# Moving an attention step's output product ahead of the transposes and the second scores

### What is the reference?

```python
x = x + 0.5 * ffn(layernorm(x))      # x: 2 x 512 x 512, float32; ffn with LoRA, hidden 1376
x = x + attn(layernorm(x))
x = x + 0.5 * ffn(layernorm(x))

def attn(hidden):                    # 32 heads, 128 + 64 wide, latent rank 64, causal
    ...
    probs = softmax(where(causal, (qf @ kf.T) * scale, min))
    o = probs @ v
    return o.transpose(0, 2, 1, 3).reshape(b, s, H * VD) @ Wo
```

### What was edited?

On TensorE the output product stands directly behind the first scores, ahead of the first transposes. ScalarE copies the first and second turned groups one after the other and takes the second exponentials behind them. VectorE adds the output product between the first and the second row maxima, and two of its normalizations stand behind the second row maxima.

```diff
@@ TensorE
                     for n in range(3):
                         if u < UNITS:
                             scores(u, n)
-                        if n == 1 and out_of(u) is not None:
+                        if n == 0 and out_of(u) is not None:
                             out_product(out_of(u))
                         turn_probs(u - 2, n)
@@ ScalarE
                 for u in STEPS:
-                    probs_turned(u - 2, 0)
                     if u < UNITS:
                         exponentials(u, 0)
+                    probs_turned(u - 2, 0)
+                    probs_turned(u - 2, 1)
+                    if u < UNITS:
                         exponentials(u, 1)
-                    probs_turned(u - 2, 1)
                     probs_turned(u - 2, 2)
                     if u < UNITS:
                         exponentials(u, 2)
@@ VectorE
                     if u < UNITS:
                         row_max(u, 0)
-                        row_max(u, 1)
-                    if u in (UNITS - 3, UNITS - 1, UNITS):
+                    if u == UNITS:
                         normalize(u - 1)
                     if out_of(u) is not None:
                         add_out(out_of(u))
+                    if u < UNITS:
+                        row_max(u, 1)
+                    if u in (UNITS - 3, UNITS - 1):
+                        normalize(u - 1)
                     if u < UNITS:
                         row_max(u, 2)
```

### Where does the old version spend its time?

One profiled execution on the slowest core, in us unless ns is written; L12 is line 12 of the kernel. 1 busy time (PEld: TensorE's weight loads), 2 busy tenths in 40 slices (PEclk: granted clock), 3 DMA queues, 4 the chain that ended last, 5 costly groups with the idle time before them and its releaser, 6 DMA issues.

```text
span 889.5 us, 13305 instructions
## 1 busy us (share of the span) xinstructions
PE 876.2 (98%) x4747; PEld 706.7 (79%) x4747; DVE 549.3 (62%) x1463; ACT 473.8 (53%) x1188; POOL 238.5 (27%) x286
## 2 busy tenths in 40 slices
PE   8999999999998999999999999999999999999998
PEld 8788888888876878787878777787877788888886
DVE  7877463444788677777777777777776721232222
ACT  4333223335698778788788888887876200010000
POOL 3003022140325443534344434434340130000000
PEclk9999999999999899999999999999999999999999
DMA  9985311100201011101110111000015910000001
GB/s 312 353 347 213 142 31 51 57 1 0 75 12 64 21 49 48 43 6 49 48 48 1 48 49 49 13 36 27 28 68 226 427 61 1 0 35 14 1 1 47
DMA packets 17938, 69.00 MB, mean 78 GB/s; under 512 B 2128, under 2 KB 4336, under 8 KB 15056
## 3 DMA queue, kind: packets, MB, share of 16 engines
q1 hardware_dynamic: 17360, 67.08, 20.3%
q10 hardware_dynamic: 512, 1.07, 0.4%
HBM read 48.74 MB, written 19.40 MB: 77 GB/s over the span
## 4 chain that ended last, share of the span: by engine, by line
PE 91%; DVE 4%; ACT 3%; issue 1%; DMA 1%; POOL 0%; SPq 0%; ACTq 0%; POOLq 0%
PE bank L678 27%; PE bank L691 13%; PE bank L911 13%; PE bank L983 9%; PE bank L956 7%; PE bank L935 7%; PE bank L866 2%; PE bank L867 2%; PE bank L868 2%; PE bank L846 2%; PE bank L869 2%; PE bank L870 2%; PE bank L835 1%; PE bank L745 1%; DVE stat L1460 1%; DVE PR L1715 1%
## 5 line engine op out<-in xcount | busy, mean ns | idle before, releaser
L678 PE MATMUL bank<-XT,W 128*128 128x512 f32 x1056 | 251.1, 391 | 1.1 <-ACT XT L1132 0.8
L678 PEld LDWEIGHTS bank<-XT,W 128*128 128x128 f32 x1056 | 196.5, 188 | 42.5 <-issue 1.0
L1288 ACT ACTIVATE PR<-PR,low 128x512 f32<-128x512 f32 (+3 forms) x256 | 142.5, 558 | 54.9 <-DVE low L1704 54.4
L560 POOL TENSOR_TENSOR QF<-QF,SB 64x512 f32<-64x512 f32 x64 | 82.1, 1282 | 238.7 <-DVE SB L1688 236.2
L1158 ACT ACTIVATE S<-bank 128x512 f32<-128x512 f32 x44 | 26.3, 598 | 194.3 <-PE bank L678 194.3
L1704 DVE CUSTOM_DVE_ANT_0 PR<-bank,mask 128x512 f32<-128x512 f32 (+3 forms) x256 | 116.1, 485 | 21.6 <-PE bank L911 18.9
L1529 DVE TENSOR_TENSOR H<-bank,S 128x512 f32<-128x512 f32 x44 | 30.3, 689 | 150.2 <-PE bank L678 150.0
L691 PE MATMUL bank<-W,HH 128*128 128x512 f32 x352 | 109.6, 392 | 1.4 <-issue 1.4
L935 PE MATMUL bank<-ident,PR 128*128 128x128 f32 x640 | 101.6, 275 | 4.3 <-DVE PR L1715 4.0
L1299 ACT COPY PT<-bank 128x512 f32<-128x512 f32 (+1 forms) x192 | 93.6, 512 | 21.7 <-PE bank L935 21.0
L983 PE MATMUL bank<-WVO,OT 128*128 128x512 f32 x384 | 102.2, 403 | 0.0
(11 more groups left out here) (146 smaller groups left out, 1224.2 us busy)
## 6 DMA issues: line engine op xcount, KB each, us to landing
w_scratch<-W SPq DMA_DIRECT2D x11, 1536.0 KB, 7.3
W<-w_scratch SPq DMA_DIRECT2D x11, 1536.0 KB, 9.8
PV<-in_pair_v SPq DMA_DIRECT2D x16, 576.0 KB, 3.8
WF<-in_ffn_w SPq DMA_DIRECT2D x10, 768.0 KB, 13.8
PQ<-in_pair_q SPq DMA_DIRECT2D x16, 448.0 KB, 4.4
WF<-in_lora_j SPq DMA_DIRECT2D x10, 144.0 KB, 12.5
xres<-in_x SPq DMA_DIRECT2D x4, 256.0 KB, 5.5
xres<-in_x SPq DMA_DIRECT2D x1, 1024.0 KB, 16.0
```

The costliest lines, as they stand in the source:

```text
L560: nc.gpsimd.tensor_tensor(QF[r, h, :], QF[r, h, :], SB2[r, :], ALU.add).then_inc(s_qadd, 1)
L678: mm = pe.matmul(b[:], W[slot(j, n)][:, 2 * i + w, k * P:(k + 1) * P], XT[:, x, k, :], start=((k, w, x) == order[0]), stop=((k, w, x) == o ...
L1288: nc.scalar.activation(PR[u % 4][:, i:i + N], PR[u % 4][:, i:i + N], ACT.Exp, bias=low[:, u % 4, q:q + 1], scale=-1.0, accum_out=sums[:, u ...
```

### How long did it take before?

| | |
|---|---|
| median of 3 runs | 890.26 us (890.13 to 891.53) |
| profiled execution | 891.28 us, span 889.5 us |
| TensorE (PE) busy | 876.2 us, 98% |
| VectorE (DVE) busy | 549.3 us, 62% |
| ScalarE (ACT) busy | 473.8 us, 53% |
| GpSimd (POOL) busy | 238.5 us, 27% |
| PE's share of the chain that ended last | 91% |

### What did the forecast say?

TensorE, 60.00 us busy in 60.00, was taken as the bound. 26 holes of about 1.1 us made 29 us, taken as 28, with nothing for the other terms: 918 us, range 902 to 925.

### Faster or slower?

The kernel now needs 3.9% more time.

The changed kernel takes 925.72 us (median of 4 runs, 925.24 to 926.27) against 890.25 us: ratio 1.0393, 95% interval 1.0381 to 1.0405, that is 35.5 us slower. The profiled execution spans 923.5 us against 889.5.

The account below looks back on a forecast made before the run.

Parts of the forecast that it names:

- TensorE is the bound and only new waits can move the time: At the changed place TensorE is busy 60.00 us of 60.00; reordering saves nothing, only new waits on its path count.
- The output product waits for the rotation of the first query tile, in 26 units: In even units 10 to 60, the output matmuls wait for their PSUM bank until VectorE's first multiplication of the rotation.
- The hole is 1.1 us, 0.43 of it from the shorter cover and 0.7 from ScalarE's later swap copies: TensorE's wait before the output matmuls in 26 even units: about 1.1 us each, 29 us in all.
- the shorter cover: Transposes no longer cover the bank wait: release at 528.24 against 527.91, plus some 0.1 us, a 0.43 us hole.
- ScalarE's later swap copies: ScalarE's second turned copy goes ahead of the second exponentials; its work delays the swap and rotation by 0.7 us.
- the 0.1 us that was allowed from the release to the first matmul: Estimated time from the PSUM bank's release to the first output matmul, some 0.1 us, included in the 0.43 us hole.
- What ScalarE wins early in the unit is not on the path: ScalarE's gain early in the unit was claimed to lie off the path; no size was given for it.
- Adding the output out earlier on VectorE costs nothing: VectorE's earlier addition of the output product was claimed to cost nothing.
- The way to the other side: ScalarE's earlier first copy ends swap and rotation 0.4 us earlier, no hole: 890.3 or 889.8 us; same 0.04, faster 0.03.

### Why was the prediction right in its main wait and missed a second one?

The change costs 35.5 us (925.72 against 890.25 us, ratio 1.0393). The main cause is that the output product, moved forward on a TensorE that has no idle time, now waits in 26 even units for its PSUM bank, until ScalarE has copied the swapped rows out of the query tile in it and VectorE has multiplied that tile, the first step of its rotation. That hole is 1.11 us in the profile of the changed kernel, 26 x 1.11 = 29 us. A second wait, of the last transposes for a copy that ScalarE now makes later, costs the other 7.1 us: with that copy put back in even units the kernel took 918.64 us, still 28.4 us above the kernel before.

- **TensorE is the bound and only new waits can move the time: right.** It was busy for 60.00 us of 60.00 before and for 56.95 of 60.00 after, with the clock granted at 1.00 in both, and every loss found is a place where it waits. The Trainium skill, page "PSUM — Partial Sum Buffer", section "Engine vs sequencer instructions", states that matmuls start and complete in program order and that ScalarE's and VectorE's queues are strictly first in, first out. For TensorE the trace agrees: nothing overtook the output product at 532.41 us, although the transposes behind it needed only data that were long there.
- **The output product waits for the rotation of the first query tile, in 26 units: right.** The waits list VectorE's multiplication as its releaser 26 times. With only the odd units changed that wait is gone and the kernel takes 896.05 us; with only the even units changed it is there and the kernel takes 909.86 us.
- **The hole is 1.1 us, 0.43 of it from the shorter cover and 0.7 from ScalarE's later swap copies: the total right, the parts slightly off.** Measured are 1.11 us in the even units with a weight product and 1.17 in the others. When the swap is in time, 0.51 us stay in the former (the swap put ahead of ScalarE's last copy and exponentials) and 0.56 in the latter (only even units changed). So the shorter cover is worth 0.5 us instead of 0.43, although the 0.1 us that was allowed from the release to the first matmul was 0.06 (532.35 to 532.41 us), and ScalarE's delay 0.6 instead of 0.7. Putting the swap ahead took 918.64 us to 904.54 us, so ScalarE's order in the odd unit, an engine busy 51% of the time, sets half of the hole.
- **"What ScalarE wins early in the unit is not on the path": this is the step that failed.** The prediction looked at the copy of the second turned group, which moved ahead, and passed over the copy of the first, which moved behind the first exponentials; it put this term of the sum at nothing without a row that showed it. In even units the query rotation keeps VectorE busy, so these exponentials come late, the copy comes later still, and the last transposes, which reuse the copied bank, start 0.29 us late by the timeline. With that copy put back in even units the kernel took 918.64 us, 7.1 us less. This second wait is what carried the time past the predicted range: 918 us was forecast, with 925 as the upper end, and 918.64 us is what the kernel takes without the second wait. That these two agree so closely is in part luck: the prediction's own sum gave 29 us, and it took 28 without saying why.
- **Adding the output out earlier on VectorE costs nothing: not contradicted, but not shown by itself.** No kernel changed VectorE alone. The change also moved two normalizations behind the second row maxima. In the kernel with only odd units changed, transposes waited 1.24 and 0.38 us for normalizations near the end of the loop, 1.6 us once and not in each unit; the changed kernel's matmuls wait for normalizations no longer than those of the kernel before (4.0 us in 2 waits in both).
- **The way to the other side, ScalarE running ahead thanks to an earlier first copy so that no hole forms,** did not come about. In an even unit the first turned group's copy comes later, and in the odd unit the swap copies do. In the changed kernel VectorE sat idle 1.43 us for the swap copy ahead of the multiplication, against 0.80 us before.

The losses are not additive. Odd units changed cost 5.7 us, even units changed 19.6 us, both 35.5 us: the odd unit's delay of the swap lies under cover as long as the even unit has its transposes and second scores ahead of the output product, and costs 26 x 0.6 = 15.6 us once it hasn't.

### What carries over to other kernels?

When an instruction group moves forward on a saturated in-order engine, list the wait in front of each group that changes its place, follow each back to the engine that releases it, and compare its release time with the new start, not with the old one. Do the same for every group on the other engines that moves *back* by even one place: here one copy behind one set of exponentials cost 7.1 us. Where two units alternate, run the change in one parity at a time; it tells which unit pays and which one causes.

### What did the runs show that I had not expected?

The list of waits understates such a hole. It gives TensorE's matmuls 22.9 us of waiting for 26 waits, 0.88 us each, where the distance between neighbours' starts shows 1.11 us, and TensorE's busy time rose from 876.2 to 885.0 us with the same 4747 matmuls. Part of the difference is the weight load. Unhindered, it starts 0.24 us ahead of its matmul and lies under the one before (541.14 and 541.38 us); behind the wait, load and matmul both stand at 532.41 us.

```profile
532.41 1.22 PEld L983 LDWEIGHTS bank<-WVO,OT 128*128 128x128 f32 x6 [1.28 <-DVE QF L1685]
...
541.14 1.35 PEld L983 LDWEIGHTS bank<-WVO,OT 128*128 128x128 f32 x6
```

The Trainium skill, page "TensorE: Matmul & The Clock Gate", section "Step-by-step: what each phase is for", says that TensorE pulls weight loads ahead of matmuls in flight. The trace agrees for the free case, and shows no load pulled ahead of the wait, which in this program stands in front of the first load of the group as well.
